# The subtraction that finishes a tile's split, moved from GpSimd to VectorE

**Profile.** The page is one execution under the profiler, slowest core; times in us unless marked ns, Lnnn a source line. Parts: engine busy times, 40 slices in busy tenths (PEclk is TensorE's granted clock), DMA queues, the critical chain, the costliest instruction groups (busy, mean ns, idle before and its releaser), DMA issues.

```text
span 1318.4 us, 23111 instructions
## 1 busy us (share of the span) xinstructions
PE 1202.9 (91%) x6284; PEld 1055.6 (80%) x6285; DVE 853.3 (65%) x675; ACT 284.0 (22%) x288; POOL 407.3 (31%) x168
## 2 busy tenths in 40 slices
PE   0499989998898999699999999999999999999996
PEld 0388989888888999588888888888887887888885
DVE  7788568884478554597755666561639929927940
ACT  1342323222222232111111111111111111111110
POOL 5144534444444454232222222222221321222220
PEclk9999989999999999799999999999999999999998
DMA  6146677678887665798775777674657857766421
GB/s 162 65 156 213 207 231 225 206 230 235 236 247 218 234 239 191 183 260 198 196 191 125 193 194 195 159 184 119 166 144 177 208 132 174 186 157 151 128 73 43
DMA packets 154808, 238.35 MB, mean 181 GB/s; under 512 B 14098, under 2 KB 112530, under 8 KB 154770
## 3 DMA queue, kind: packets, MB, share of 16 engines
q1 hardware_dynamic: 90866, 134.60, 39.4%
q10 hardware_dynamic: 63904, 103.31, 26.2%
HBM read 170.46 MB, written 70.03 MB: 182 GB/s over the span
## 4 chain that ended last, share of the span: by engine, by line
PE 56%; issue 25%; POOL 13%; DVE 3%; DMA 1%; DVEq 0%; ACTq 0%; POOLq 0%; ACT 0%; SPq 0%
PE prod_ps L1078 54%; POOL x_in L370 12%; PE prod_ps L1014 2%; DVE wt L825 1%; DVE wt L821 1%; DVE turned L816 1%; POOL big L360 0%; DMA x_dram<-x_in 0%; DMA x_in<-in_x_dram 0%; PE turned_ps L970 0%; POOL big L359 0%; DVE raw L814 0%; POOL big L364 0%; POOL big L363 0%; DMA xn<-x_dram 0%
## 5 line engine op out<-in xcount | busy, mean ns | idle before, releaser
L1078 PE MATMUL prod_ps<-wt,u_split 128*128 x3312 | 756.2, 391 | 19.1 <-ACT u_split L495 12.8
L1078 PEld LDWEIGHTS prod_ps<-wt,u_split 128*128 128x128 f32 x3312 | 625.0, 189 | 150.0 <-issue 20.1
L1014 PE MATMUL prod_ps<-t_split,u_split 128*128 128x400 f32 (+7 forms) x2304 | 381.3, 323 | 9.9 <-DVE u_split L788 9.9
L1014 PEld LDWEIGHTS prod_ps<-t_split,u_split 128*128 128x128 f32 x2304 | 367.5, 192 | 21.7 <-DVE u_split L788 12.0
L384 POOL TENSOR_TENSOR u_split<-plain,u_split 128x1024 fp32r<-128x1024 f32 x69 | 175.6, 2545 | 584.5 <-ACT u_split L495 584.5
L370 POOL TENSOR_TENSOR x_in<-x_in,y 128x1024 f32<-128x1024 f32 x63 | 210.2, 3337 | 281.7 <-DVE y L796 281.7
L889 DVE STREAM_TRANSPOSE plain<-xn 128x1024 f32<-128x1024 f32 x69 | 85.0, 1232 | 194.1 <-POOL u_split L384 187.8
L502 ACT COPY res<-prod_ps 128x1024 f32<-128x1024 f32 x69 | 70.0, 1015 | 607.2 <-PE prod_ps L1078 607.2
L825 DVE TENSOR_TENSOR wt<-turned,wt 128x2048 f32 (+1 forms) x64 | 165.2, 2581 | 9.0 <-DVE wt L821 9.0
L796 DVE SCALAR_TENSOR_TENSOR y<-step_row,len_f,prod_ps 128x912 f32<-128x912 f32 x64 | 74.4, 1162 | 130.2 <-PE prod_ps L1014 130.0
L816 DVE STREAM_TRANSPOSE turned<-raw 128x2048 f32<-128x2048 f32 x64 | 148.0, 2312 | 2.2
(11 more groups left out here) (158 smaller groups left out, 123.5 us busy)
## 6 DMA issues: line engine op xcount, KB each, us to landing
raw<-in_L_cond_weight_dram SPq DMA_DIRECT2D x256, 256.0 KB, 5.3
xn<-x_dram ACTq DMA_DIRECT2D x138, 256.0 KB, 3.6
out_dram<-res ACTq DMA_DIRECT2D x138, 256.0 KB
x_in<-in_x_dram SPq DMA_DIRECT2D x64, 512.0 KB, 4.1
strip<-kpad_dram SPq DMA_DIRECT2D x64, 512.0 KB, 4.8
x_dram<-x_in ACTq DMA_DIRECT2D x64, 512.0 KB, 4.0
kpad_dram<-kmat SPq DMA_DIRECT2D x4, 64.0 KB, 3.6
c_sb<-in_L_cond_C_dram SPq DMA_DIRECT2D x1, 32.0 KB, 2.2
```

Source lines behind the costliest of these rows:

```text
L1014: ins = T.matmul(acc[:, lo:hi], u[:, lhs, m, :], t[:, rhs, lo - P * m:hi - P * m], start=(m == 0 and (lhs, rhs) == (0, 0)), stop=last, ski ...
L1078: ins = T.matmul(prod_ps[:, s, HALF * half:HALF * half + HALF], u_split[s][:, lhs, c, :], wt[:, bass.ds(at_buf + at_w, HALF)], start=(c == ...
```

**Starting point.**

- time before, median of 3 runs: 1317.49 us (1313.81 to 1319.96)
- the profiled execution: its own time, its span: 1320.12 us, 1318.4 us
- granted clock of TensorE, mean: 0.979
- busy: TensorE matmuls, VectorE, ScalarE, GpSimd: 1202.9, 853.3, 284.0, 407.3 us
- products' matmuls (L1078), first stretch without a gap in the timeline: 2064 (43 tiles) in 469.89 us from 543.36 us
- GpSimd, subtraction of a tile (L384): 69, mean 2545 ns
- VectorE, turning a tile (L889): 69, mean 1232 ns
- ScalarE, high part of a tile (L495): 69, mean 1052 ns
- stretch 1100 to 1150 us: TensorE busy, granted clock: 46.97 us, 0.93

**Task.**

```python
def _L0_cond_ref(u, log_dt, C, log_A_real, A_imag, D, length):
    K = _get_kernel(log_dt, C, log_A_real, A_imag, Lq)      # one filter of 1024 taps per channel
    y = irfft(rfft(u, n=2*Lq) * rfft(K, n=2*Lq))[..., :Lq]
    y = y + u * D[:, None]
    return y * (arange(Lq) < length[:, None])[:, None, :]

def _L1_cond_ref(x, adapter_ids, weight):                   # weight: 16 x 1024 x 1024
    w = weight[adapter_ids]
    return einsum('bsi,boi->bso', x, w)

x = x + _L0_cond_ref(x, ..., length)                        # 128 x 64 x 1024
x = x + _L1_cond_ref(x, adapter_ids, weight)
```

**Patch.** The function `tile_rest`, which waits for a tile's high part and subtracts it from `plain`, goes from GpSimd's program into VectorE's, where it stands directly behind each `tile_turn`. GpSimd's loop over tiles is gone. The waits and semaphores stay as they were.

```diff
@@ GpSimd @@
-            def tile_rest(t, s):
-                pool.wait_ge(tile_high, t + 1)
-                high, low = (u_split[s][:, i, :, :].rearrange("p c b -> p (c b)") for i in range(2))
-                nc.gpsimd.tensor_tensor(low, plain[:, :], high, ALU.subtract).then_inc(tile_low, 1)
-
-            with pool.Fori(0, SURE // BUFS) as pair:
-                for s in range(BUFS):
-                    tile_rest(pair * BUFS + s, s)
...
@@ VectorE @@
+            def tile_rest(t, s):
+
+                dve.wait_ge(tile_high, t + 1)
+                high, low = (u_split[s][:, i, :, :].rearrange("p c b -> p (c b)") for i in range(2))
+                V.tensor_tensor(low, plain[:, :], high, ALU.subtract).then_inc(tile_low, 1)
+
...
             tile_turn(0, 0, 0)
             low()
+            tile_rest(0, 0)
             tile_turn(0, 1, 1)
             matrix_piece(1, EARLY, 1, PIECES + EARLY)[0]()
+            tile_rest(1, 1)
             with dve.Fori(0, (SURE - CHUNK) // BUFS) as pair:
                 for s in range(BUFS):
                     t = pair * BUFS + s
                     make_pieces(t, load_step(t))
                     tile_turn(pair + 1, t + BUFS, s)
+                    tile_rest(t + BUFS, s)
...
                                     tile_turn(pair + 1, t + BUFS, s)
+                                    tile_rest(t + BUFS, s)
```

**Outcome.** Run time went up by 2.3%.

The changed kernel takes 1351.73 us, median of 4 runs (1348.27 to 1354.36). The kernel before took 1318.72 us (median of 4, 1313.81 to 1327.41) on the same chip; the ratio is 1.0229, with a 95% interval of 1.0183 to 1.0274. So the change makes the kernel slower, by about 30 us (24 to 36 us); whether that is more than 2% the interval leaves open. The profiled execution has a span of 1349.4 us against 1318.4 us, 31.0 us more.

A forecast was written before the change was run, and what follows sets the result against it. TensorE was taken to bound the products at 10.9 us a tile. Four-tile runs 15 us, two-tile adapters 15, three-tile adapter 5 and clock 8 sum to 43 us, giving 1360 us, 8 times in 10 between 1338 and 1380.

The forecast's parts named there:

- The lost lead: VectorE's start of a step's pieces: from some 5 us ahead of the product to about 4 us into it, 8 to 9 us lost.
- The two adapters of two tiles: In the products, TensorE waits about 10.5 us at each for VectorE's matrix pieces instead of 3.2 us: 15 us more.
- The adapter of three tiles: In the products, the one adapter with three tiles was forecast to cost 5 us.
- The runs of adapters with four tiles: VectorE's step takes 11.4 us against 10.9; lag grows 0.5 us a tile, TensorE waits 2 us for some seven matrices: 15 us.
- The clock: TensorE's granted clock falls around more and longer waits, as it fell to 0.93 around one before: some 8 us.
- The strongest way to the other side: VectorE's subtraction shortens without GpSimd; if its lead stays, 6.3 us of waits and the clock's loss vanish: 1308 us; faster 0.03.

**Why the forecast of a slower kernel came true, and where its sum was off.**

**Main cause.** VectorE's program waits, directly behind turning tile t+2, for that tile's high part, which ScalarE may only cast when product t is done and its result copied. Before, it waited only for GpSimd's subtraction of tile t+1, whose high part may be cast one product earlier. So at the first adapter of two tiles VectorE starts the pieces of the next adapter's matrix 3.6 us into a product instead of 4.7 us ahead of it, and where an adapter has only two or three tiles TensorE then waits for the matrix: 11.1, 11.1 and 6.2 us, where it waited 3.3, 3.0 and nothing before. That is 22.1 of the 28.5 us by which the products grew. It is the wait's place, not the work: with the wait alone and the subtraction still on GpSimd the kernel was slower by a ratio of 1.0331 (1.0270 to 1.0393), more than the change's 1.0229; with all the subtractions on VectorE but placed behind the pieces the ratio was 1.0005 (0.9973 to 1.0037).

**The lost lead, forecast as 8 to 9 us: right.** It came to 8.3 us, read from the same piece's cast against the end of the product in both traces.

**The two adapters of two tiles, forecast as 10.5 us of waiting each: right.** They wait 11.12 and 11.09 us. Two matrix pieces in one step take VectorE 13.4 us, and there are two such steps and two tiles to turn in 21.8 us of products; a start 8 us later goes into the wait almost whole.

**The adapter of three tiles, forecast as 5 us: right in kind, 6.2 us measured.**

**The runs of adapters with four tiles, forecast as 15 us over some seven matrices: this step failed.** TensorE waited there three times, 0.56, 0.22 and 1.26 us, 2.0 us in all. The forecast took it that the lag grows by 0.5 us a tile and that nearly every matrix pays its four tiles' worth, 2 us. Both were off. A step of one piece takes VectorE 11.2 us, not 11.4 us: in the kernel after the first casts of two consecutive matrices, four steps apart, begin at 608.52 and 653.37 us, 44.85 us apart, so the lag grows by 0.3 us a tile over the product's 10.9 us, not by 0.5 us. And not every matrix pays, as an adapter of more than four tiles gives VectorE a tile without pieces, on which it catches up whole:

```profile
849.50 1.23 DVE L875 TENSOR_TENSOR u_split<-plain,u_split 128x1024 fp32r<-128x1024 f32 x1 [1.12 <-ACT u_split L474]
850.83 1.25 DVE L868 STREAM_TRANSPOSE plain<-xn 128x1024 f32<-128x1024 f32 x1
857.98 1.22 DVE L875 TENSOR_TENSOR u_split<-plain,u_split 128x1024 fp32r<-128x1024 f32 x1 [5.90 <-ACT u_split L474]
```

These lines are VectorE's timeline of the kernel after: behind the fourth piece it turns a tile at once and then idles 5.90 us, and it starts the next matrix as late as the wait makes it, no later. The lag that then grows first uses up slack:

```profile
752.39 2.29 DVE L804 TENSOR_TENSOR wt<-turned,wt 128x2048 f32 x1 [0.16 <-DVE wt L800]
...
756.09 1.01 ACT L481 COPY res<-prod_ps 128x1024 f32<-128x1024 f32 x1 [8.29 <-PE prod_ps L1067]
```

The first matrix behind such a tile was ready at 754.68 us, 1.4 us before the result of the last product with the old matrix was copied, and TensorE did not wait; the second, ready at 799.53 us, came 0.22 us late. How close the four-tile runs stand to the edge shows in the run with the wait alone: there a step took 11.5 us, and the waits were 1.44, 2.31, 2.27 and 1.18 us.

**The clock, forecast as 8 us: about half.** The same 3312 matmuls were busy for 760.5 us instead of 756.2 us, 4.3 us. The granted clock fell in the stretches of the three long waits or directly behind them, when TensorE had sat idle for 11, 11 and 6 us; behind the waits of 0.56 and 0.22 us it stayed at 1.00. A figure such as 0.86 is the mean of time at 2.4 GHz and time at 1.2 GHz. Behind each of the three waits the low clock was short: it was 0.69 from 1028.70 to 1034.00 us, 0.53 from 1139.50 to 1145.00 us and 0.63 from 1257.00 to 1262.00 us, and 1.00 in the 5 us behind each of these. Windows of the kernel after (TensorE busy, weight loads, VectorE, ScalarE, GpSimd, granted clock, DMA share, GB/s):

```profile
930.00:980.00 50.00, 50.00 (x222) 41.42 (x221) 36.66 (x26) 10.13 (x10) 0.00 (x0) 1.00 0.62 157
980.00:1030.00 50.00, 38.88 (x169) 31.87 (x169) 30.38 (x22) 7.00 (x7) 0.00 (x0) 0.92 0.58 146
...
1130.00:1180.00 50.00, 40.47 (x168) 33.30 (x169) 39.83 (x28) 8.26 (x8) 0.00 (x0) 0.86 0.70 178
1180.00:1230.00 50.00, 50.00 (x223) 41.39 (x221) 23.49 (x17) 8.67 (x9) 0.00 (x0) 1.00 0.48 128
1230.00:1280.00 50.00, 43.79 (x186) 35.84 (x185) 37.86 (x28) 7.55 (x8) 0.00 (x0) 0.93 0.55 138
```

**The sum.** 43 us were forecast over the time before; the products grew by 28.5 us (24.2 us of waits, 4.3 us of clock). The excess is the 13 us of the four-tile runs and the 4 us of the clock, less some 2 us by which the short adapters waited longer than forecast. The time, 1351.73 us, lies in the range of 1338 to 1380 us, 8 us below the likeliest case; that it is no further below is in part luck, as the medians differ by 33 us where the products of the profiled executions grew by 28.5 us, and 2.5 us of the profiled difference lie ahead of the products.

**The strongest way to the other side, 1308 us if VectorE kept its lead, does not come true even then.** With the subtraction on VectorE but behind the pieces, which keeps the lead, TensorE still waited 2.94 and 2.30 us at the adapters of two tiles, and the time was that of before (1321.71 against 1319.99 us). VectorE's operations do get shorter without GpSimd beside them, but the subtractions themselves take the place of what is saved.

**What to carry to other kernels.**

On an engine that works in the order of its program, ask of a moved operation first what it waits for and which work behind it that wait will hold back, and only then what it takes: here 1.22 us of work a tile cost nothing in one place, and its wait cost about 30 us in another. Put such an operation behind the work that must run ahead, as late as its consumer and the reuse of its buffer allow. A wait that shifts an engine from ahead of the bottleneck to behind it is paid where that engine has least slack, at the shortest groups, and little elsewhere; so sum it group by group, and let every group with slack reset the lag.

**What the runs showed of the hardware.**

A subtraction of VectorE with two operands in SBUF that began beside GpSimd's subtraction did not share with it, it waited for it. In the kernel before, GpSimd subtracted here:

```profile
1004.82 2.53 POOL L384 TENSOR_TENSOR u_split<-plain,u_split 128x1024 fp32r<-128x1024 f32 x1 [8.77 <-ACT u_split L495]
```

VectorE's subtraction for a piece began at 1005.26 us and took 4.24 us; it ended 2.15 us after GpSimd's, as if nearly all of its usual 2.29 us lay behind it. Its mean over the products' pieces fell from 2.61 us to 2.29 us when GpSimd's work was gone, that of the small operation on the diagonal from 0.76 us to 0.48 us, and that of the cast of a piece from 1.32 us to 1.23 us. Over 57 or 58 of each that is 39 us of VectorE's time given back for the 84.5 us that the subtractions take: it was busy for 526.1 us from 540 us on, against 483.9 us, half of the growth that the added work alone would make. The Trainium skill, page "SBUF — State Buffer", section "SBUF: two separate sides", says that the port pair that GpSimd shares with VectorE, for operations of VectorE with two inputs in SBUF among others, is an exclusive lock, held by whichever began first for its whole instruction, and that the other blocks in full; this trace agrees, with the 4.24 us above.

In the run in which VectorE only waited for the high part, with an operation that does nothing (a nop) behind the wait, its next piece began 2.70 us after the high part was done, later than the 2.49 us of the same wait with a whole subtraction behind it. In the kernel before it was 2.48 us from the end of GpSimd's subtraction, which VectorE then waited for (930.76 us), to the same piece (933.24 us), with the turning of a tile between. The three figures suggest that VectorE needs about this time to issue the next step, and that the moved work went into it. What the nop itself takes is not shown, so this stays an inference.
